# A graph, state-space and expert layer on eight cores: the activations of u and z by Silu, the faded state on GpSimd, the residual added on TensorE, C stored by itself, and new orders on all five engines

**Trace summary.** One profiled execution on the slowest core, in us unless ns is written; L12 is line 12 of the kernel. 1 busy time (PEld: TensorE's weight loads), 2 busy tenths in 40 slices (PEclk: granted clock), 3 DMA queues, 4 the chain that ended last, 5 costly groups with the idle time before them and its releaser, 6 DMA issues.

```text
span 287.3 us, 3171 instructions; the slowest of 8 cores (278.1 to 287.3 us)
## 1 busy us (share of the span) xinstructions
PE 200.9 (70%) x720; PEld 126.6 (44%) x720; DVE 207.7 (72%) x660; ACT 163.8 (57%) x337; POOL 153.6 (53%) x93
## 2 busy tenths in 40 slices
PE   0397999695799968999827855140564567467996
PEld 0374555353253453444413312130463455347895
DVE  1613152657967598799599798997899999994345
ACT  2532461699759796476563577966736656500450
POOL 0000001994699960864693399696998887501000
PEclk9999999798599955999965977555569755975899
DMA  6999669995998999999341124457353400000000
GB/s 69 327 335 312 200 174 236 260 329 159 189 182 222 226 235 251 304 288 252 78 159 61 74 73 110 72 152 187 83 138 79 116 26 0 1 0 2 9 0 11
DMA packets 16860, 42.96 MB, mean 150 GB/s; under 512 B 1493, under 2 KB 6197, under 8 KB 16586
## 3 DMA queue, kind: packets, MB, share of 16 engines
q1 hardware_dynamic: 16842, 42.77, 55.8%
HBM read 42.37 MB, written 0.39 MB: 149 GB/s over the span
## 4 chain that ended last, share of the span: by engine, by line
PE 28%; DVE 24%; DMA 23%; issue 11%; POOL 6%; SPq 4%; ACT 3%; POOLq 0%; DVEq 0%; ACTq 0%
DMA b_row<-bc_rows 18%; PE GRAPH L354 9%; DVE drive L757 8%; POOL drive L875 6%; PE SPARE L378 6%; DVE HS L760 5%; DMA adj_sb<-in_adj 3%; PE GRAPH L472 3%; PE HS L354 3%; SPq L327 3%; DMA bc_rows<-xps 2%; DVE prod L781 2%; DVE drive L764 2%; PE SPARE L385 1%; PE RING L458 1%
## 5 line engine op out<-in xcount | busy, mean ns | idle before, releaser
L875 POOL TENSOR_TENSOR drive<-dtu,b_row 128x768 f32<-128x768 f32 (+2 forms) x80 | 151.6, 1924 | 92.2 <-DMA b_row<-bc_rows 72.2
L590 ACT ACTIVATE RING<-after,a_neg 128x512 f32<-128x512 f32 (+2 forms) x160 | 91.9, 597 | 42.6 <-DVE HS L760 27.6
L354 PE MATMUL GRAPH<-adj_sb,xn 128*128 128x512 f32 (+2 forms) x128 | 54.4, 583 | 14.9 <-DMA adj_sb<-in_adj 11.5
L764 DVE SCALAR_TENSOR_TENSOR drive<-RING,drive 128x256 f32<-128x256 f32 (+2 forms) x96 | 49.7, 552 | 20.2 <-ACT RING L590 10.4
L354 PEld LDWEIGHTS GRAPH<-adj_sb,xn 128*128 128x128 f32 x128 | 27.4, 219 | 38.4 <-issue 17.3
L757 DVE CUSTOM_DVE_ANT_0 drive<-RING,drive,faded 128x256 f32<-128x256 f32 (+1 forms) x64 | 34.1, 532 | 4.6 <-POOL drive L875 3.5
L378 PE MATMUL SPARE<-h_t,w_tap 128*128 128x384 f32 (+2 forms) x80 | 33.0, 568 | 4.5 <-ACT h_t L535 2.9
L760 DVE TENSOR_TENSOR_SCAN HS<-RING,state,drive 128x128 f32<-128x128 f32 x64 | 31.5, 492 | 2.3
L414 PE MATMUL OWNB<-prod,consts 128*128 128x256 f32 x64 | 22.5, 493 | 7.8 <-DVE prod L781 7.8
L458 PE MATMUL SPARE<-x_now,w 128*128 128x128 f32 (+1 forms) x72 | 13.1, 340 | 18.1 <-DVE after L724 9.3
L378 PEld LDWEIGHTS SPARE<-h_t,w_tap 128*128 128x128 f32 x80 | 16.7, 213 | 20.1 <-issue 16.6
(11 more groups left out here) (137 smaller groups left out, 264.3 us busy)
## 6 DMA issues: line engine op xcount, KB each, us to landing
adj_sb<-in_adj SPq DMA_DIRECT2D x20, 512.0 KB, 10.0
b_row<-bc_rows SPq DMA_DIRECT2D x20, 512.0 KB, 5.1
adj_sb<-in_adj SPq DMA_DIRECT2D x16, 384.0 KB, 10.8
b_row<-bc_rows SPq DMA_DIRECT2D x16, 384.0 KB, 8.3
w<-in_w SPq DMA_DIRECT2D x2, 1364.0 KB
c_row<-bc_rows SPq DMA_DIRECT2D x2, 1024.0 KB, 14.8
xn<-in_x SPq DMA_DIRECT2D x4, 256.0 KB, 7.7
w<-in_w SPq DMA_DIRECT2D x2, 512.0 KB
```

Of the source, the lines that this page charges most:

```text
L354: pe.matmul(GRAPH_OF[k][:, 0:T], xn[:, i, :], src[:, i % PIECE[k], :], start=(i == 0), stop=(i == JT - 1))\
L590: act.activation(RING[at % RINGS][:, 0:T], after[:, b, h, 1:T + 1], ACT.Exp, scale=a_neg[:, h, n:n + 1])\
L764: dve.scalar_tensor_tensor(mine[:, 0:W], ring[:, 0:W], 1.0, mine[:, 0:W], ALU.mult, ALU.mult, accum_out=into[:, h, n:n + 1]).then_inc(S["d ...
L875: pool.tensor_tensor(drive[:, at % DRIVES, :, 0:T], dtu[:, k % 2, :, 0:T], over(rows[:, i % B_STATES[k], :].unsqueeze(1), [P, HALVES, T]), ...
```

**Starting point.**

- median of 3 runs: 286.66 us (286.17 to 286.72)
- the profiled execution's own time, span of its slowest core: 289.14 us, 287.3 us
- spans of the 8 cores: 278.1 to 287.3 us
- PE, DVE, ACT, POOL busy: 200.9, 207.7, 163.8, 153.6 us
- POOL idle before `drive`, for a DMA of B: 72.2 of 92.2 us
- chain that ended last: PE 28%, DVE 24%, DMA 23%, issue 11%, POOL 6%
- DMA in all: 42.96 MB, 16,860 packets, 6,197 of them under 2 KB

**Reference program.**

```python
h = relu(adj @ layernorm(x) @ gcn_w + gcn_b); h = layernorm(h) * ln_g + ln_b    # 2048 x 128
xc, z = split(h @ w_in)                              # 2048 x 256 each
u = silu(conv4(xc) + conv_b)                         # causal, 4 taps
dbc = u @ w_xp                                       # 8 of dt, 16 of B, 16 of C
dt = softplus(dbc[:, :8] @ w_dt + b_dt)
hst = exp(dt * A) * hst + dt * B * u                 # scan over 2048 rows, 256 channels x 16 states
y = (hst @ C + u * D_skip) * silu(z)
x = x + y @ w_out
logits = layernorm(x) @ router_w.T                   # 8 experts, the best 2 by softmax, renormed
x = x + sum_e gate_e * (silu(xn @ w1_e.T) * (xn @ w3_e.T)) @ w2_e.T
```

**Patch.** u comes from one Silu pass on ScalarE, with the bias inside it, and has two buffers; the gate of z too, read from a spare bank, in which z now takes its turn between x and xp. Silu is in another table than Exp and Ln, so `table` loads one at each switch. The faded state and the addition of the sums to it go from VectorE to GpSimd. The residual is added by a product of TensorE with the identity, in the bank of w_out. B and C are stored apart, C only for the own rows. In the routing the subtraction of the largest logit becomes a bias, and the copy of the indices goes to ScalarE. All five orders are new. The diff, cut (of the old orders only that of pool is shown; the new ones are whole but for the start of pe):

```diff
     "sp": """
+        load_x:0@0 load_adj:0@0 load_x:1-2@0 load_adj:1@0 load_x:3@0 load_adj:2-3@0 load_adj:0@1 load_cst:0@0 load_adj:1-3@1
+        load_w:0-1@0 load_adj:4-7@1 load_adj:0-3@2 store_b:0@0 load_adj:4-5@2 load_b:0@0 load_adj:6@2 load_b:1@0
+        load_adj:7@2 load_b:2@0 load_adj:0@3 load_b:3@0 load_adj:1-7@3 store_b:0@1 load_b:0-2@1 load_adj:0-1@4 load_b:3@1
+        load_adj:2-3@4 load_b:4@1 load_adj:4@4 load_b:5@1 load_adj:5-6@4 load_b:6@1 load_adj:7@4 load_b:7@1 store_b:0@2
+        store_c:0@0 load_b:0@2 load_c:0@0 load_b:1@2 load_own:0@0 load_ffn:0@0 load_b:2@2 load_ffn:1@0 load_b:3@2
+        load_ffn:2@0 load_b:4@2 load_ffn:3@0 load_b:5@2 load_ffn:4@0 store_b:0@3 load_b:6-7@2 load_b:0-5@3 store_b:0@4
+        store_c:0@1 load_c:0@1 load_b:6-7@3 load_b:0-7@4 store:0@0 store:0@1""",
...
+        graph:11-15@1 graph:0-1@2 g:0@1 graph:2-8@2 turn:0@1 graph:9-15@2 x:0-1@1 g:0@2 xp:0@1 dt:0-1@1 turn:0@2 graph:0-3@3
+        x:0@2 graph:4-7@3 own.z:0@0 x:1@2 graph:8-10@3 own.y_skip:0@0 graph:11-15@3 xp:0@2 g:0@3 dt:0-1@2 turn:0@3 graph:0@4
+        x:0@3 graph:1-2@4 x:1@3 graph:3@4 xp:0@3 graph:4@4 dt:0@3 graph:5-6@4 dt:1@3 graph:7-9@4 own.y:0@0 graph:10-14@4
+        own.y:1@0 graph:15@4 own.y:2@0 g:0@4 own.y:3-4@0 turn:0@4 x:0@4 own.y:5@0 x:1@4 own.y:6@0 own.z:0@1 xp:0@4 own.y:7@0
+        dt:0-1@4 own.w_out:0@0 own.x_turn:0@0 own.route:0@0 own.y_skip:0@1 own.up1:0@0 own.up3:0@0 own.up1:1@0 own.up3:1@0
+        own.down:0@0 own.up1:2@0 own.up3:2@0 own.down:1@0 own.up1:3@0 own.up3:3@0 own.down:2@0 own.up1:4@0 own.y:0-5@1
+        own.up3:4@0 own.up1:5@0 own.y:6-7@1 own.up3:5@0 own.w_out:0@1 own.down:3-4@0 own.x_turn:0@1 own.down:5@0 own.up3:0@1
+        own.up1:0-1@1 own.up3:1@1 own.up1:2@1 own.route:0@1 own.up1:3@1 own.down:0@1 own.up3:2-3@1 own.down:1@1 own.up3:4@1
+        own.up1:4-5@1 own.down:2@1 own.up3:5@1 own.down:3-5@1""",
     "act": """
...
+        x_rows:0@0 norm_x:0-2@0 x_rows:1-2@0 norm_x:4-6@0 norm_x:8@0 x_rows:3@0 norm_x:9-10@0 norm_x:12-14@0 a_exp:0@0
+        graph_z:0@0 graph_g:0@0 graph_rows:0@0 graph_h:0@0 x:0-1@0 xp:0@0 abs:0@0 ew:0@0 low:0@0 ln:0@0 abs:1@0 graph_z:0@1
+        ew:1@0 low:1@0 ln:1@0 graph_g:0@1 decay:0@0 graph_rows:0@1 decay:1-6@0 graph_h:0@1 decay:7-12@0 graph_z:0@2
+        decay:13-18@0 x:0-1@1 decay:19@0 graph_g:0@2 decay:20@0 xp:0@1 graph_rows:0@2 decay:21@0 abs:0@1 ew:0@1 low:0@1
+        graph_h:0@2 ln:0@1 decay:22-24@0 abs:1@1 ew:1@1 decay:25@0 low:1@1 decay:26-27@0 ln:1@1 decay:28-30@0 x:0@2
+        decay:31@0 fade:0@1 decay:0-4@1 x:1@2 own.z:0@0 decay:5-12@1 graph_z:0@3 decay:13-14@1 xp:0@2 decay:15@1 graph_g:0@3
+        decay:16@1 abs:0@2 decay:17@1 graph_rows:0@3 ew:0@2 decay:18-19@1 low:0@2 decay:20@1 ln:0@2 abs:1@2 graph_h:0@3
+        ew:1@2 decay:21-23@1 low:1@2 decay:24@1 ln:1@2 decay:25-31@1 fade:0@2 decay:0-2@2 x:0-1@3 decay:3@2 xp:0@3
+        decay:4-10@2 abs:0@3 ew:0@3 decay:11@2 abs:1@3 ew:1@3 low:0@3 decay:12-14@2 ln:0@3 low:1@3 decay:15@2 ln:1@3
+        graph_z:0@4 decay:16-18@2 graph_g:0@4 decay:19-22@2 graph_rows:0@4 decay:23-24@2 graph_h:0@4 decay:25-27@2 x:0@4
+        decay:28-29@2 fade:0@3 decay:30-31@2 x:1@4 own.z:0@1 decay:0-1@3 xp:0@4 decay:2-5@3 abs:0@4 decay:6@3 ew:0@4 low:0@4
+        decay:7-8@3 ln:0@4 decay:9-11@3 own.x_turn:0@0 abs:1@4 ew:1@4 decay:12-13@3 low:1@4 ln:1@4 decay:14-20@3
+        own.route:0@0 own.top_at:0@0 own.top_exp:0@0 fade:0@4 decay:21-22@3 own.silu:0@0 decay:23-26@3 own.silu:1@0
+        decay:27-31@3 own.silu:2@0 decay:0-2@4 own.silu:3@0 decay:3-6@4 own.silu:4@0 decay:7-31@4 own.silu:5@0
+        own.x_turn:0@1 own.silu:0-1@1 own.route:0@1 own.silu:2@1 own.top_exp:0@1 own.silu:3@1 own.top_at:0@1 own.silu:4-5@1""",
     "dve": """
...
+        stats_x:0@0 norm_x:3@0 nm_x:0@0 stats_x:1-2@0 nm_x:1@0 norm_x:7@0 norm_x:11@0 nm_x:2@0 stats_x:3@0 norm_x:15@0
+        nm_x:3@0 prep:0@0 graph_rows:0@0 graph_norm:0@0 fold:0@0 top:0@0 q:0@0 dt:0@0 after:0@0 top:1@0 dtu:0@0 q:1@0 dt:1@0
+        dtu:1@0 after:1@0 graph_rows:0@1 sum:0@0 graph_norm:0@1 sum:1-19@0 graph_rows:0@2 sum:20@0 graph_norm:0@2 sum:21@0
+        top:0@1 q:0@1 dt:0@1 sum:22@0 dtu:0@1 after:0@1 sum:23-24@0 top:1@1 sum:25-29@0 q:1@1 sum:30@0 dt:1@1 dtu:1@1
+        after:1@1 sum:31@0 sum:0-15@1 graph_rows:0@3 sum:16-17@1 graph_norm:0@3 top:0@2 sum:18-20@1 q:0@2 dt:0@2 dtu:0@2
+        after:0@2 sum:21@1 top:1@2 sum:22-24@1 q:1@2 sum:25@1 dt:1@2 sum:26-27@1 dtu:1@2 sum:28@1 after:1@2 sum:29-31@1
+        sum:0-3@2 own.prod:0@0 sum:4-7@2 own.prod:1@0 sum:8-9@2 top:0@3 sum:10-11@2 top:1@3 own.prod:2@0 sum:12@2 q:0@3
+        sum:13-15@2 dt:0@3 own.prod:3@0 sum:16-19@2 graph_rows:0@4 own.prod:4@0 sum:20@2 graph_norm:0@4 sum:21@2 dtu:0@3
+        after:0@3 sum:22@2 q:1@3 sum:23@2 dt:1@3 own.prod:5@0 sum:24@2 dtu:1@3 sum:25@2 after:1@3 sum:26-27@2 own.prod:6@0
+        sum:28-31@2 own.prod:7@0 sum:0-1@3 own.gate_y:0@0 sum:2-5@3 own.rows:0@0 sum:6@3 top:0@4 sum:7-8@3 q:0@4
+        own.norm:0@0 sum:9@3 dt:0@4 after:0@4 sum:10-11@3 top:1@4 sum:12-13@3 q:1@4 sum:14-17@3 dt:1@4 after:1@4 own.top:0@0
+        dtu:0-1@4 sum:18-21@3 own.gates:0@0 sum:22@3 own.step:0@0 own.hidden:0@0 sum:23-26@3 own.step:1@0 sum:27@3
+        own.hidden:1@0 sum:28-31@3 own.step:2@0 own.hidden:2@0 sum:0-1@4 own.step:3@0 sum:2-3@4 own.prod:0@1 sum:4-7@4
+        own.prod:1@1 sum:8-11@4 own.prod:2@1 sum:12-15@4 own.prod:3@1 sum:16-19@4 own.prod:4@1 sum:20-23@4 own.prod:5@1
+        sum:24-27@4 own.hidden:3@0 own.prod:6@1 sum:28@4 own.step:4@0 sum:29-31@4 own.prod:7@1 own.hidden:4@0 own.step:5@0
+        own.gate_y:0@1 own.mix:0@0 own.rows:0@1 own.hidden:5@0 own.norm:0@1 own.mix:1-2@0 own.hidden:0-1@1 own.top:0@1
+        own.hidden:2-3@1 own.gates:0@1 own.hidden:4@1 own.mix:0@1 own.hidden:5@1 own.mix:1-2@1""",
     "pool": """
-        set:0@0 drive:0-15@0 drive:0-15@1 drive:0-15@2 drive:0-7@3 own.rows:0@0 drive:8-15@3 drive:0-15@4 own.rows:0@1""",
+        set:0@0 drive:0-15@0 drive:0-2@1 fade:0@1 drive:3-15@1 drive:0-1@2 state:0@1 fade:0@2 drive:2-15@2 drive:0-3@3
+        fade:0@3 drive:4-5@3 own.rows:0@0 drive:6-15@3 drive:0@4 state:0@3 fade:0@4 drive:1-15@4 own.rows:0@1""",
 }
...
+        u = sb("u", [P, 2, HALVES, TMAX])
...
+        Y, X2, XT, RT = OWNB[:, 0:256], OWNB[:, 256:384], OWNB[:, 384:512], OWNB[:, 0:E]
...
+        USES = [(use, k) for k in range(K) for use in (["x0", "x1"] + ["z"] * (k in OWN) + ["xp", "dt0", "dt1"])]
+
+        def spare(use, k):
+            return SPARE[USES.index((use, k)) % 2]
+
+        def spare_free(pe, at):
+
+            if at < 2:
+                return
+            use, k = USES[at - 2]
+            if use in ("x0", "x1"):
+                pe.wait_ge(S["act_u"], 2 * k + int(use[1]) + 1)
+            elif use == "z":
+                pe.wait_ge(S["act_z2"], OWN.index(k) + 1)
+            elif use == "xp":
+                pe.wait_ge(S["act_xps"], k + 1)
+            else:
+                pe.wait_ge(S["dve_dtu"], 2 * k + int(use[2]) + 1)
+                pe.wait_ge(S["dve_after"], 2 * k + int(use[2]) + 1)
...
-                elif what == "store_bc":
+                elif what == "store_b":
                     sp.wait_ge(S["act_xps"], k + 1)
-                    sp.dma_start(bc_rows[k][:, :], xps[BC0:, 0:WIDTH[k]]).then_inc(S["st_bc"], 16)
+                    sp.dma_start(b_rows[k][:, :], xps[BC0:BC0 + NS, 0:WIDTH[k]]).then_inc(S["st_b"], 16)
+                elif what == "store_c":
+                    c = OWN[k]
+                    sp.wait_ge(S["act_xps"], c + 1)
...
                 elif what == "load_c":
-                    sp.wait_ge(S["st_bc"], 16 * (OWN[k] + 1))
+                    sp.wait_ge(S["st_c"], 16 * (k + 1))
                     if k == 0:
                         sp.wait_ge(S["dve_fold"], 1)
                     else:
                         sp.wait_ge(S["dve_prod"], PAIRS * k)
-                    sp.dma_start(c_row[:], bc_rows[OWN[k]][NS:, LEAD[OWN[k]]:].partition_broadcast(P)).then_inc(S["ld_c"], 16)
+                    sp.dma_start(c_row[:], c_rows[k].partition_broadcast(P)).then_inc(S["ld_c"], 16)
...
             def own_piece(what, i, k):
                 c = OWN[k]
                 cols = slice(LEAD[c], WIDTH[c])
                 if what == "z":
+                    spare_free(pe, USES.index(("z", c)))
                     pe.wait_ge(S["act_h"], c + 1)
+                    for h in range(HALVES):
+                        mm = pe.matmul(spare("z", c)[:, h * P:(h + 1) * P], w_in[:, DI + h * P:DI + (h + 1) * P],
+                                       h_t[:, c % 2, PRE + LEAD[c]:PRE + LEAD[c] + P], start=True, stop=True)
+                    mm.then_inc(S["pe_z"], 1)
+                elif what == "y_skip":
+                    pe.wait_ge(S["act_u"], 2 * c + 2)
                     if k:
                         pe.wait_ge(S["act_lg"], k)
                     for h in range(HALVES):
-                        mm = pe.matmul(Z[:, h * P:(h + 1) * P], w_in[:, DI + h * P:DI + (h + 1) * P],
```

(107 more changed lines are left out.)

**Effect.** Faster: a run takes 6.7% less time than it did.

The changed kernel took 267.96 us (266.48 to 268.24) against 286.69 us for the kernel before: a ratio of 0.9332, 95% interval 0.9288 to 0.9375, 18.7 us less. The forecast was 278.7 us, with 269 to 286.5 us. Some executions run at a lower clock and some per cent slower; ratios and intervals are of the others alone, and so can differ by a few tenths of a us from what the medians give.

What follows compares the result with a forecast made beforehand. DMA engines were taken to bound the kernel up to about 139 us, then VectorE with GpSimd beside it. From 286.7 us, minus 4, minus 5, plus 2, minus 1 gave 278.7 us, range 269 to 286.5 us.

Steps and rivals of the forecast that it cites:

- the step on the DMA stage: Up to about 139 us, DMA engines the limit: one packed C load and steadier mixing with expert weights, estimated at 4 us.
- The bytes hardly change: In the first stage, limited by DMA, the bytes hardly change; C's 1,024 KB load took 14.8 us, two B loads 10.2 us.
- 9 us of work from VectorE: Second stage: four u products 2.9 us, faded products about 4 us, z, residual and routing copies about 2 us; 5 us counted.
- u was priced at its product alone: Second stage: VectorE loses four u products of 732 ns, 2.9 us; ScalarE drops two of three passes per u, some 10 us.
- the 2 us for the switches: ScalarE loads about 12 more tables at 1.28 us, 15 us; each switch stops decays VectorE eats, so 2 us added.
- The faded state was sized from the right row: Second stage: VectorE loses two or three faded products of 1.68 us, about 4 us.
- The fear that GpSimd couldn't follow: Second stage: 32 wide drives of 2.36 us take 74.6 us, plus the faded state, so only 5 of 9 us count.
- 1 us was forecast: The tail gives back about 1 us by a shorter residual and routing.
- The strongest way to the other side: Silu switches of nearly 4 us outlast three decay banks and stall VectorE; faded state delays chunk borders; slower 0.11.
- the way to 290 us: The prediction's slower case: seven Silu switches at 2 us against a saving of 10 give 290 us; slower 0.11.

**Why the gain was 18.7 us and not 8.**

**The sum had no term for what the new orders give together with the new operations, and that was the larger part.** The prediction counted operations taken from VectorE, table loads added, one load of C repacked, and a shorter residual and routing, together 8 us; to the new orders of the five engines it gave nothing. The kernel with all new operations in the old orders took 281.6 us, about 5 us less than before. The new orders without the new operations took 293.6 us, some 7 us more than before (ratio 1.0229). Together they took 268.0 us. So some 14 of the 18.7 us need both, and the cause of the measured time is the pair: operations that shorten the chain to the next chunk's dt, and lists laid out for that shorter chain. For the same reason the prices found by undoing one part don't add up: u by three passes again costs 14.7 us, the old DMA order 12.9 us.

**Up to chunk 2: the step on the DMA stage named the wrong thing.** The prediction had 4 us there, from C's packing and a steadier mixing with the expert weights. With C unpacked again the kernel took 269.2 us, about 1 us more and not resolved. The 5.4 us that came on the mean of the cores lie almost whole ahead of GpSimd's first drive (at 49.1 us before, 44.0 us after), long before C is loaded. Of these, 1.0 us is an earlier store of B, and 4.1 us are its way out and back: from the store of B of chunk 0 to the first drive it took 14.0 us before and 9.9 us after. The order of the DMA issues sets much of that: 12.4 us with the old order in the changed kernel, and with the new operations and all other orders old, 13.6 us with the old and 10.7 us with the new DMA order.

But it must fit the other lists. With the old DMA order the changed kernel took 280.9 us, and its cores ended between 262.6 and 279.5 us: TensorE's new list has a product of chunk 1 ahead of the norm of chunk 0 and waits for its adj piece (4.15 us on core 2). With the new DMA order and the old lists of the other engines it was 285.9 us: VectorE stands before the later convolution weights, and in chunk 1 GpSimd waits 8.2 us for B, whose loads stand behind adj pieces that wait for TensorE's old list (0.7 us with the old DMA order). "The bytes hardly change" was right (42.96 to 42.86 MB) and decided nothing.

**Chunks 2 and 3: the mechanism was right, the sizes were not.** The prediction took 9 us of work from VectorE, let 5 us of it count since GpSimd couldn't follow, and added 2 us for table loads: 3 us net. Measured were 7.4 us with the operations alone and 8.0 us in all, both with the reserve that the profiled execution before is a long one. The new operations in the old orders took 11.8 us of work from VectorE (86.1 to 74.3 us, mean of the cores), and 4.5 us came back as idle time. With the new orders its work there is 80.8 us, as gates and steps of the first block move in, and its idle time falls from 8.4 to 5.7 us. Two terms were mis-sized.

First, u was priced at its product alone. Put back by three passes in the changed kernel, it cost 10.7 us in these chunks: 2.5 us of work and 8.1 us of idle time. It isn't so much that VectorE waits for the passes (9.3 us on core 1, but 6.4 us of that in chunk 0); the longer chain holds up ScalarE, which waits 13.2 us for the product behind u where it waited 1.4 us, and with it the decays that VectorE needs. Of VectorE's idle time in chunks 2 and 3, 4.0 us more than in the changed kernel are for decays and 4.8 us more for the last product with C of the first block (means of the cores). With the steps behind u placed later the kernel took 294.5 us, so it wasn't cured there.

Second, the 2 us for the switches. There were 14 more loads, 18 us of ScalarE, where 12 were counted. What they cost wasn't isolated; the run with u by three passes had 10 loads fewer than the changed kernel and was 14.7 us slower, so the chain outweighs them. The Trainium skill, "ScalarE: Activation LUTs", What ACT_TABLE_LOAD costs, has a load at about 1283 ns whatever the set, and the trace agrees: 18 loads of 1283 ns. The section adds a drain of about 1380 ns to each switch; here 1.31 us passed from the end of the instruction before a load to the start of the one behind it (median of 144 loads on 8 cores), so the switch cost the load alone.

**The faded state was sized from the right row and for an incomplete reason.** Taking it off VectorE was to save about 4 us. With it and its addition put back on VectorE the kernel took 271.1 us, 3.2 us more, 3.5 us of it in chunks 2 and 3. Its 1.68 us were mostly not work: on GpSimd the same product takes 0.25 us, and on VectorE it takes 0.18 us where no drive runs. Of the 32 faded products on the 8 cores before, 27 took 0.58 to 2.08 us, and every one of these ended 0.05 us behind the end of the drive of GpSimd that ran when it began. The fear that GpSimd couldn't follow didn't come true for this part, since it pays 1.0 us for all four. The Trainium skill, "SBUF — State Buffer", Who interferes with whom, says that an instruction of VectorE with two inputs in SBUF contends with a GpSimd instruction that reads SBUF, and that the later one blocks. The faded product has both inputs there, and the trace agrees with its 1.48 to 1.83 us on the slowest core before. Other operations that the change moved or dropped show the same wait: in the new orders without the new operations, faded, state, sz, top_d and the copy of the indices took 9.7 us in chunk 3 on core 1.

**Chunk 4 and the tail: 1 us was forecast, 6.3 us came.** The residual and the shorter routing were to give the 1 us, and the new operations in the old orders gave 0.8 us. The new orders without any new operation give nearly all of the 6.3 us (41.5 and 25.4 us against 43.4 and 29.6), so this is the missing term by itself. In chunk 4 VectorE was busy 42.3 us before and 40.1 us after: steps and products of the first block's experts now stand ahead of it. In the tail the time from the last product with C to the transposed rows fell from 9.7 to 5.4 us on the mean of the cores. With one group of down products put back ahead of the transposition it was 6.3 us, so that place gives 0.9 us there. Most of the rest goes with TensorE's speed: on the slowest cores the granted clock was 0.53 in this stretch before and 1.00 after (of its two levels, 1.2 and 2.4 GHz, near the lower and at the higher), and a down product took 0.23 and 0.13 us. Before, that low clock followed a stretch in which TensorE was busy 4.19 of 10 us at 0.83; after, the fall to 0.50 lay earlier, in chunk 4, where VectorE set the pace. All 8 cores of every run with TensorE's new list show it so, with either set of operations. What in that list moved the fall wasn't isolated, and no run changed the clock alone.

**The strongest way to the other side** was that each Silu switch stalls VectorE. On the slowest cores VectorE's longest wait for a decay in the products of `sum` was 4.0 us, and those waits came to 14.6 us against 10.4 us before. That is 4.2 us more, where the way to 290 us had 14 us for seven switches; against it stand the 8.3 us that VectorE waited for the passes of u before, and that are gone.

**What to carry to other kernels.**

When a change shortens a chain and lays the lists anew as well, give the lists a term of their own, and build the two halves apart: here one alone gave a quarter of the gain and the other a loss. Read where each stage begins and ends, and ask at the start and the tail which issue or which place in a list the first waiting instruction stands behind. The price of an operation on an engine with an in-order list is its duration plus the wait ahead of it plus the waits of those who stand behind it, so read the idle column beside the mean. A tiny operation with a mean of 1 to 2 us may be a wait in disguise: look at what ends at the same moment on another engine.

**What the runs showed of the hardware.**

- Some small operations of VectorE end with the drive of GpSimd that runs when they begin. Before, on all 8 cores: faded up to 2.08 us (0.18 us with no drive), the copy of two indices 2.12 us (0.17), the norm of the own rows out of SBUF 2.18 us (0.34). In the changed kernel top_sum took 2.27 us beside a drive and 0.16 us in the tail, where GpSimd stands still.
- It isn't a matter of size: beside a drive the maximum of 8 logits took 0.14 us, bn_aggr 0.14 to 0.18 us, and the norm of the own rows 0.41 us once it read PSUM, in the changed kernel.
- The same operations with another order of DMA issues spread the ends of the cores over 16.9 us (262.6 to 279.5) in place of 6.3 us (260.0 to 266.3), by waits ahead of chunk 2.
- Where TensorE's clock falls went with the lists: with TensorE's old list the first five us of the tail had 0.50 to 0.65 on all cores, with the new one 0.94 and more, whatever the operations.
